# Bulk loads of an attention core moved behind the landing of the rows of maxima

**Profiler page.** One profiled execution on the slowest core, in us unless ns is written; L12 is line 12 of the kernel. 1 busy time (PEld: TensorE's weight loads), 2 busy tenths in 40 slices (PEclk: granted clock), 3 DMA queues, 4 the chain that ended last, 5 costly groups with the idle time before them and its releaser, 6 DMA issues. The chain is left out here.

```text
span 2613.3 us, 40704 instructions
## 1 busy us (share of the span) xinstructions
PE 2269.7 (87%) x12388; PEld 1196.7 (46%) x12437; DVE 1513.8 (58%) x4167; ACT 1282.9 (49%) x1986; POOL 747.0 (29%) x902
## 2 busy tenths in 40 slices
PE   6978989869799999998619999498996989999975
PEld 3433444446333333334519999355664632222233
DVE  6876767636567777773600000445554668888856
ACT  4745556616446666664103333123322757777765
POOL 5541111214532233212040000264443431222220
PEclk9979999989789999999759999798997979999987
DMA  4755667335854455523645555210001784665332
GB/s 133 214 151 114 150 147 154 111 117 177 274 115 110 117 127 129 136 85 111 208 169 192 181 181 181 70 49 1 1 1 39 239 262 90 138 147 128 100 117 73
DMA packets 219006, 342.10 MB, mean 131 GB/s; under 512 B 42052, under 2 KB 141892, under 8 KB 209476
## 3 DMA queue, kind: packets, MB, share of 16 engines
q1 hardware_dynamic: 186804, 272.61, 38.6%
q10 hardware_dynamic: 28944, 58.86, 6.7%
q0 software_dynamic: 3072, 8.39, 1.0%
HBM read 226.02 MB, written 111.80 MB: 129 GB/s over the span
## 5 line engine op out<-in xcount | busy, mean ns | idle before, releaser
L1172 ACT ACTIVATE core_probs<-core_t 128x1024 f32<-128x1024 f32 (+3 forms) x768 | 684.7, 916 | 415.0 <-PE core_t L1093 185.5
L1051 PE MATMUL core_s<-core_ks,core_qs 96*128 96x512 bf16 (+3 forms) x1536 | 511.1, 372 | 49.2 <-DVE core_rowmax L1237 36.1
L1090 PE MATMUL core_t<-core_qs,core_ks 99*128 99x512 bf16 (+3 forms) x1536 | 483.1, 360 | 26.8 <-DMA core_qs<-core_maxrow 22.8
L1237 DVE CUSTOM_DVE_ANT_0 core_scratch<-core_s,core_add_q 128x512 f32<-128x512 f32 x512 | 342.1, 690 | 147.4 <-PE core_s L1051 136.6
L1077 PE MATMUL core_o<-core_probs,core_vs 128*32 128x512 f32 (+3 forms) x3072 | 370.4, 554 | 1.0 <-ACT core_probs L1172 0.9
L1051 PEld LDWEIGHTS core_s<-core_ks,core_qs 96*128 96x128 bf16 x1536 | 146.8, 98 | 477.6 <-DVE core_rowmax L1237 238.3
L1240 DVE TENSOR_REDUCE core_rowmax<-core_s 128x1 f32<-128x512 f32 x512 | 325.1, 683 | 53.8 <-PE core_s L1051 53.7
L1237 DVE CUSTOM_DVE_ANT_0 core_scratch<-core_s,core_ahead_q 128x128 f32<-128x128 f32 (+3 forms) x512 | 236.0, 487 | 105.0 <-PE core_s L1051 97.2
L961 POOL CAST core_maxpart<-core_rowmax 128x16 bf16<-128x16 f32 x96 | 18.9, 196 | 822.4 <-issue 799.2
L1090 PEld LDWEIGHTS core_t<-core_qs,core_ks 99*128 99x128 bf16 x1536 | 147.4, 99 | 152.3 <-DMA core_qs<-core_maxrow 26.9
L1794 DVE TENSOR_TENSOR moe_y<-moe_bank,moe_b 128x256 f32<-128x256 f32 x39 | 16.6, 425 | 323.1 <-PE moe_bank L1735 323.1
(11 more groups left out here) (232 smaller groups left out, 3175.4 us busy)
## 6 DMA issues: line engine op xcount, KB each, us to landing
moe_w1t<-in_moe_w ACTq DMA_DIRECT2D x39, 1024.0 KB, 4.9
qk_split<-proj_parts SPq DMA_DIRECT2D x96, 384.0 KB, 4.6
v_heads<-proj_v SPq DMA_DIRECT2D x24, 1024.0 KB, 7.4
core_vs<-v_heads SPq DMA_DIRECT2D x24, 1024.0 KB, 10.8
core_over<-attn_recips SPq DMA_DIRECT2D x96, 256.0 KB
attn_turned<-core_turned SPq DMA_DIRECT2D x96, 256.0 KB, 7.1
core_qs<-qk_split SPq DMA_DIRECT2D x48, 384.0 KB, 5.6
core_ks<-qk_split SPq DMA_DIRECT2D x48, 384.0 KB, 8.2
```

The source lines that it names most:

```text
L1051: nc.tensor.matmul(s_bank[slot_of(u) % RING_BANKS][:, 0:n], qs[par][0:SROWS, h, i * P:(i + 1) * P], ks[par][0:SROWS, h, 0:n], start=True, ...
L1090: last = nc.tensor.matmul(out, ks[par][0:MROWS, h, kt * P:(kt + 1) * P], qs[par][0:MROWS, h, c0:N], start=True, stop=not masked)
L1172: nc.scalar.activation(probs[s % 2][:, 2 * pair:2 * pair + 2, c0:N], t_bank[pair][:, :, c0:N], ACT.Exp, scale=scale).then_inc(s_exp[pair], 1)
L1237: nc.vector.tensor_tensor_reduce(out=scratch[slot_of(u) % RING_BANKS][:, 0:n], in0=bank[:, 0:n], in1=add, scale=1.0, scalar=-3.0e38, op0=A ...
```

**Old kernel.**

| what | value |
|---|---|
| median of 3 runs | 2621.07 us (2616.64 to 2622.13) |
| the profiled execution, its own time | 2615.1 us |
| its span | 2613.3 us |
| TensorE busy | 2269.7 us, 87% of the span |
| VectorE busy | 1513.8 us, 58% |
| ScalarE busy | 1282.9 us, 49% |
| mean granted TensorE clock | 0.927 of full speed |
| causal core, 160 to 620 us: TensorE busy, DMA share, rate | 388.59 us, 0.51, 128 GB/s |
| last core, 2130 to 2520 us: TensorE busy, DMA share, rate | 385.26 us, 0.53, 126 GB/s |
| key stacks, 384 KB part, median from issue to landing | 8.2 us |
| values, 1024 KB, median from issue to landing | 10.8 us |
| TensorE waiting for `core_qs<-core_maxrow`, whole span | 22.8 us in 10 waits |

**Task.**

```python
# causal attention of layer 0 (norms of q and k left out, they cancel but for the scales)
q, k, v = silu(x @ Wq.T), silu(x @ Wk.T), silu(x @ Wv.T)        # 16 heads of 16
scores = where(tril, (q @ k^T) * q_scale * k_scale, -inf)
x = x + (softmax(scores) @ v) @ Wo.T
...
# cross attention of layer 0 (mask) and of layer 1 (no mask), keys and values from ctx
scores = where(mask, -1e15, (Q @ K^T) / sqrt(16))
x = x + (softmax(scores) @ V) @ Wo + bo
```

**Change tried.** Before, the loads for batch nth+2 were issued in batch nth: half 0 after step 7, half 1 and the values at the end of the batch. After, half 0 is still loaded for nth+2 in batch nth, but behind the landing of the row of quad 3. Half 1 and the values are loaded for nth+1 in batch nth: the values behind the landing of the row of quad 1, half 1 behind that of quad 2. Batch 0, the loads for batch 1 ahead of it, and batch 7 stay as they were.

```diff
+            def row_landed(nth, q):
+
+                sp.wait_ge(s_mrow[q % 2], nth * 32 + q // 2 * 16 + 16)
+
             def sp_batch(it, par, nth, left=2):
...
                     quads(nth, par, p)
                     if left == 0:
                         load_attn(p)
+                    if p < 2 and nth and left:
+                        row_landed(nth, p + 1)
+                        if p == 0:
+                            wait_apart(ph, sp, s_pv[1], nth * (STEPS // 2))
+                            load_values(nth + 1, 1 - par)
+                        else:
+                            sp.wait_ge(s_t[1], nth * STEPS)
+                            load_half(1, nth + 1, 1 - par)
                     if p == 2 and left == 2:
+                        row_landed(nth, 3)
                         sp.wait_ge(s_t[1], nth * STEPS + STEPS // 2)
                         load_half(0, nth + 2, par)
-                if left == 2:
-                    sp.wait_ge(s_t[1], nth * STEPS + STEPS)
-                    load_half(1, nth + 2, par)
-
-                    wait_apart(ph, sp, s_pv[1], nth * (STEPS // 2) + STEPS // 2)
-                    load_values(nth + 2, par)
```

**Forecast.** The prediction took TensorE as what the stage runs at, so removing its waits for rows of maxima shortens the end. Sum: 2621 - 12 + 2 = 2611 us, 8 times in 10 between 2602 and 2620 us.

**Outcome.** The edit saved 1.0% of the run time.

Timed against each other, the kernel after the change took 2593.78 us (median of 4 runs, 2592.2 to 2597.07) and the kernel before 2621.6 us (median of 4, 2616.64 to 2623.35). The ratio is 0.9899, 95% interval 0.9881 to 0.9916: faster by 27.8 us, 1.0%. The forecast was 2611 us, 8 times in 10 between 2602 and 2620 us. In later sessions the kernel before had medians of 2618.93 us (13 runs) and 2617.98 us (19 runs, 2610.94 to 2625.11), so its usual time is nearer 2618 us to 2619 us and the gain, if the kernel after had stayed where it was, nearer 24 to 25 us.

The account below looks back on a forecast made before the run.

Parts of the forecast that it names:

- the waits behind the batch-end loads in the causal core: Causal core: TensorE lost 21.5 us in 8 waits for rows of maxima; at most 16.0 us of it can go.
- the 5.5 us wait of batch 0: Causal core, batch 0: the largest wait, 5.54 us, stays because the diff doesn't touch that batch's loads.
- Part of it is won back: Attention cores: stalls let VectorE empty the score banks, so removing them gains two thirds to three quarters, 11 us.
- 2 us taken back for rows that still meet a load: Sync queue: a half issued some 4 us behind one row still overlaps the next for a few microseconds; costs 2 us.
- the way to the other side: Three cores, six batches: delayed half 0 meets row 0, new 1 us waits, about 2628 us; slower by over 0.2%: 0.09.
- 12 - 2 = 10 us: Whole kernel: 11 us gained in the causal core and 1 us in the last, less 2 us for rows meeting loads.

**Why the prediction was right in its direction and wrong in its size.**

**What the change did.** A quad is four heads, a quarter of a batch, and TensorE can't begin its transposed scores before a small transfer has brought the quad's row of maxima. Before, half 1 of the stacks (1.5 MB) and the values (1 MB) for the batch after the next were issued together at the end of each batch, 1.5 us ahead of that transfer for quad 1. In the causal core, where a quad lasts about 10 us, TensorE is ready for the row some 6.4 us after its sending. Behind the two loads the row took 7.9 to 9.3 us, so it came 1.6 to 3.0 us late in each of batches 1 to 6, and TensorE stood for 14.5 us in sum. After such a wait the granted clock mostly fell to 1.2 GHz for 3.4 us to 10.2 us. The change takes the pile apart. Batches 1 to 7 of that core fell from 291.3 us in one trace of the kernel before and 300.1 us in another to 274.6 us. That is the main cause of the measured 27.8 us: 9.6 us of it is the standing itself, 14.5 us less the 4.9 us that are left in a new place, and 7.1 or 15.8 us, by trace, is the half clock behind it.

How much the clock gives over all runs can be estimated from their mean granted clock: 0.9255 in 42 runs of the kernel before and 0.9305 in the four of the kernel after, which is about 390 and 360 us at 1.2 GHz. At 0.43 us each the 30 us less are worth some 13 us, a little more than the standing. It is an estimate, since that price was measured in the causal core and part of the half clock lies elsewhere.

**The place and the mechanism: right.** The forecast took its gain from the waits behind the batch-end loads in the causal core, left the 5.5 us wait of batch 0 out since its loads don't move, and gave the last core 1 us. The measured time lies 8 us below the stated range, but this part of it stands. The waits at quad 1 of batches 1 to 6 went, batch 0 kept a wait of 4.4 us, the last core's batches 1 to 7 gained 1.0 us and the masked core nothing.

**"Part of it is won back", two thirds to three quarters paid: wrong.** The forecast held that during a stall VectorE catches up, so that of 16.0 us of waits only 11 us are gained when they go. (These 16.0 us also held 1.5 us at quad 3 of batch 7, whose loads don't move.) In three comparisons the length of batches 1 to 7 follows the lost TensorE time nearly one to one. The two traces of the kernel before, equal in standing, price the half clock at 0.43 us for each; with that taken off, 9.6 us less standing in the kernel after are 9.3 us less time. Eight useless matmuls in each wait of the kernel before, 9.1 us more lost than in the kernel after, cost 9.2 us. The same matmuls in the kernel after, 11.0 us more lost, cost 10.9 us.

**The term that was missing: the clock.** The sum had waits and their catching up, and took TensorE's speed as given. The trace of the kernel before already had it: the granted clock, read batch by batch, was 0.96 in five of the six batches with a late row and 1.00 in the sixth and in batch 7 up to the sending of its last row, where no row was late. The kernel before, traced again with about the same waits (14.6 us) but with 37.5 us at 1.2 GHz in place of 17.1 us, took 8.8 us longer in this stretch, 0.43 us for each. And with eight useless matmuls put into each wait and the loads left alone, the half clock was gone from the stretch and the stretch took 283.8 us at full clock, 7.5 and 16.3 us less than in the two traces of the kernel before. In the ten executions with this filling the mean granted clock was 0.928 to 0.933, in the 19 of the kernel before beside them 0.922 to 0.927.

The spread of the kernel before goes with the clock too: its 42 runs in two sessions go from 2608 to 2625 us, and over them the time falls as the mean granted clock rises (correlation -0.81; 0.929 of full speed at 2608.47 us, 0.922 at 2623.3 us). The four kernels with the pile broken up had a mean clock of about 0.930 and a spread of 2592 to 2601 us. But late rows can't be all of it, since the kernel after with the useless matmuls, whose trace has no wait over 1.4 us there, spread from 2606 to 2620 us.

The forecast gain of 10 us lacks 17.8 us of the measured 27.8. Of these, 7.1 us are the half clock in the first trace itself, and 4 us lie behind this stretch, below. Another 7.5 us are what the timed medians differ by more than the traced pair does: the traced execution before, 2615.1 us, was on the cheaper side. No trace shows these timed runs; a second trace shows that an execution can have 20.4 us more of half clock and be 8.8 us longer by it, and the later medians say that some 3 us were chance in the first four runs. Other stretches ran about 1 us the other way.

The Trainium skill, in "TensorE: Matmul & The Clock Gate", section "HAM oscillation — how this bites in real kernels", tells of this loss: a wait for a transfer puts TensorE back to half rate, and half of the time at that rate is lost. By that page, as an estimate, 17.1 and 37.5 us would cost 8.6 and 18.8 us. The traces agree with the mechanism and nearly with the size: 7.1 and 15.8 us. They differ on how long TensorE has to stand: here waits of 1.61 to 3.3 us were followed by it, shorter than that section has it.

**2 us taken back for rows that still meet a load: the right thing, too small.** The forecast took these back because a load behind one row still overlaps the next. It was 4.9 us, at quad 0 of batches 2 to 6, whose row is sent 1.8 us behind half 0. This is also how the way to the other side was described: half 1 delays the row of quad 3 (by some 3 us, without a wait), half 0 goes out behind its landing and meets the row of quad 0, which costs about 1 us a batch. It did so in the causal core alone and was far from eating the gain. The too small term for this and the too small share for the standing cancel, which is luck: the forecast's 12 - 2 = 10 us without the clock stand against 9.6 us in the causal core and 1.0 us in the last.

**The waits for the row's landing, the part that the change is built around, did little.** Without them, each load going out 0.9 us behind the sending of a row in place of 2.2 us, the kernel took 2597.43 us, and with only the values moved 2598.33 us, with only half 1 moved 2595.35 us, against 2618.93 us. Any of these brings 20 us or more, since each leaves TensorE waiting for 1.1 us at most at any row of these batches. No run sends the moved loads ahead of their rows, so what that order would cost is not shown. The Trainium skill, in "DMA: Bandwidth & Descriptors", section "Issuing engines are not separate DMA queues", says that transfers issued by different engines run on the same DMA engines and interleave. The traces agree: the row is issued by ScalarE and the loads by the sync queue, and still the row behind 2.5 MB landed 5.8 to 7.2 us later after its sending than one with nothing ahead of it.

**What stays open.** 4 us of the traced gain lie between the last row sent in the causal core and the first in the masked core, where no code changed. The half-clock pieces there are shorter in the kernel after by 6.4 us (50.8 and 44.4 us), but the second trace of the kernel before had 50.3 us of them and was 2.1 us shorter than the first (196.6 us), so part of it differs from one execution to the next. Not all of it: the stretch took 196.6 to 198.7 us in the three traces with all loads at the batch end and 194.3 to 195.4 us in the five with the pile broken up. Some 1 us is the wait at quad 3 of batch 7, 1.5 us in one trace and 0.4 us in the other; why the rest moves is not known. Whether a given wait sets off a short piece at half clock, a long one or none was not found out: behind waits of 2.23 and 2.28 us at the same place two executions had none and 6.8 us.

**What to carry to other kernels.**

Where a small urgent transfer shares the DMA engines with bulk loads, ask what lies ahead of it, and spread the loads; measure how long after its sending it is wanted (6.4 us here); cutting the pile until it lands by then, or a microsecond later, was enough here. A wait of TensorE is to be priced twice, once for the standing and once for the clock it comes back with, and the granted clock by window says whether the second part is there. One trace is not a kernel's usual time: compare its mean granted clock with that of the other runs before its stretches are added up.

**What the runs showed of the hardware that was not expected.**

- In batches 1 to 6 of the causal core, in the two traces of the kernel before, 11 of 12 waits of TensorE, of 1.61 to 3.3 us, were followed by stretches at 1.2 GHz, of 3.4 us to 10.2 us (one of 2.23 us by none); none followed the waits of up to 1.4 us in the six traces of kernels that had only such short ones there.
- The same binary, with the same waits to a tenth of a microsecond in sum (14.5 and 14.6 us), had 17.1 us at half clock in one execution and 37.5 us in another.
- The values, 1 MB, landed 12.1 us after their issue behind half 1 (median of batches 1 to 6 of the causal core), and 6.7 us after it when issued alone behind a landed row.
- A row of maxima with nothing ahead of it landed 2.1 to 2.3 us after its sending, with 1 MB issued 1.6 us ahead of it 4.2 to 5.5 us, with 1.5 MB 6.7 to 7.4 us, with both 7.9 to 9.6 us.
- Work without use made the kernel before faster: 48 extra matmuls, some 10 us, took 6.3 us off its median.
